# The last two of eight token tiles multiplied from two fp16 parts, with another order of work in the last stage

## The edit

The products of tiles 6 and 7 are made from fp16. ScalarE writes the transposed hidden values rounded to fp16, VectorE writes the remainder, also fp16, and both parts are multiplied by an fp16 copy of the weights, which ScalarE makes once. The scale is no longer applied in the move but in a combining step on VectorE. These two products have banks 0 and 1 of their own. The bias and x of the two tiles stand beside them in the same banks, and ScalarE copies them to SBUF first.

For tiles 3, 4 and 5 VectorE moves the second half of the transpose. In TensorE's order product 5 now stands ahead of the last `sum_found`. The order of the steps of the search is different on all engines, and the calls of GpSimd, ScalarE and TensorE are shown here only in part.

```diff
+        def split_bank(t):
+
+            return bank(t - (T - 2))[:, 0:D]
+
+        def begun_bank(t):
+
+            return out_bank(t) if t < T - 2 else bank(t - (T - 2))[:, D:2 * D]
+
         found_at = bank(4)[0:1, 0:1]
+        DVE_MOVES = (3, 4, 5)
+        ACT_MOVES = [(t, part) for t in range(T) for part in range(2) if not (part and t in DVE_MOVES)]
         CHECKED = ((0, 1), (2, 3), (4, 5), (6, 7))
-        BEFORE_CHECK = (0, 3, 7, 11)
+        BEFORE_CHECK = (0, 1, 3, 5)
...
+        tfin_h = w1qT[:, :, :].rearrange("p k n -> p (k n)").rearrange("p (f d) -> p f d", f=FT)
...
+        hT_hi, hT_lo = [probs[:, 2:4, 512 * j:512 * j + 512].bitcast(FP16) for j in range(2)]
+        x4 = yT[:, 1, 0:2 * D].rearrange("p (i d) -> p i d", i=2)
...
             first_guess(0)
+            ln1(4)
+            first_guess(1)
...
+            act.wait_ge(tern_ready, 6)
+            nc.scalar.activation(tfin_h, tfin[:, :, :], ACT.Copy).then_inc(tern_ready, 1)
 
...
-                nc.scalar.activation(hT[:, t % 2, half], hidden_banks(t)[:, half], ACT.Copy,
-                                     scale=sfin[:, 0:1]).then_inc(hT_act, 1)
+                if t < T - 2:
+                    nc.scalar.activation(hT[:, t % 2, half], hidden_banks(t)[:, half], ACT.Copy,
+                                         scale=sfin[:, 0:1]).then_inc(hT_act, 1)
+                else:
+                    nc.scalar.activation(hT_hi[:, t % 2, half], hidden_banks(t)[:, half], ACT.Copy).then_inc(hT_act, 1)
+
+            def move_begun(t):
+
+                act.wait_ge(begun, t - (T - 2) + 1)
+                nc.scalar.activation(x4[:, t % 2, :], begun_bank(t), ACT.Copy).then_inc(begun_moved, 1)
 
             def final_hat(t):
 
                 act.wait_ge(x4_shift, t + 1)
-                nc.scalar.activation(xh[:, t, :], out_bank(t), ACT.Identity, bias=ne2[:, t:t + 1],
+                x4_at = out_bank(t) if t < T - 2 else x4[:, t % 2, :]
+                nc.scalar.activation(xh[:, t, :], x4_at, ACT.Identity, bias=ne2[:, t:t + 1],
                                      scale=rs2[:, t:t + 1]).then_inc(x4_hat, 1)
 
...
             count(7, 3)
-            move_hT(4, 0)
-            move_hT(4, 1)
-            count(6, 4)
+            final_hat(3)
             count(7, 4)
-            final_hat(3)
-            move_hT(5, 0)
-            move_hT(5, 1)
+            move_begun(6)
+            move_hT(6, 0)
             final_hat(4)
-            move_hT(6, 0)
             move_hT(6, 1)
-            final_hat(5)
+            move_begun(7)
             move_hT(7, 0)
             move_hT(7, 1)
+            final_hat(5)
             final_hat(6)
 
...
+            def move_hT(t):
+
+                dve.wait_ge(hT_ready, 2 * t + 2)
+                if t >= 2:
+                    dve.wait_ge(out_ready, t - 1)
+                dve.tensor_scalar(hT[:, t % 2, 512:1024], hidden_banks(t)[:, 512:1024], sfin[:, 0:1], None,
+                                  ALU.mult).then_inc(hT_dve, 1)
+
+            def rest_hT(t, part):
+
+                half = slice(512 * part, 512 * part + 512)
+                dve.wait_ge(hT_act, ACT_MOVES.index((t, part)) + 1)
+                dve.tensor_tensor(hT_lo[:, t % 2, half], hidden_banks(t)[:, half], hT_hi[:, t % 2, half],
+                                  ALU.subtract).then_inc(hT_rest, 1)
+
             def last_stats(t):
                 dve.wait_ge(out_ready, t + 1)
-                step(dve.bn_stats(st2[:, t, :], out_bank(t)))
+                if t >= T - 2:
+                    dve.wait_ge(begun_moved, t - (T - 2) + 1)
+                    step(dve.scalar_tensor_tensor(out=x4[:, t % 2, :], in0=split_bank(t), scalar=sfin[:, 0:1],
+                                                  in1=x4[:, t % 2, :], op0=ALU.mult, op1=ALU.add))
+                step(dve.bn_stats(st2[:, t, :], out_bank(t) if t < T - 2 else x4[:, t % 2, :]))
                 dve.bn_aggr(mv2[:, t, :], st2[:, t, :]).then_inc(x4_stats, 1)
 
             def last_final(t):
                 dve.wait_ge(x4_rstd, T)
-                step(dve.tensor_scalar(xh[:, t, :], out_bank(t), mv2[:, t, 0:1], rs2[:, t:t + 1], ALU.subtract, ALU.mult))
+                step(dve.tensor_scalar(xh[:, t, :], x4[:, t % 2, :], mv2[:, t, 0:1], rs2[:, t:t + 1], ALU.subtract, ALU.mult))
                 step(dve.tensor_tensor(fin_g[:, t, :], xh[:, t, :], r("gamma"), ALU.mult))
                 dve.wait_ge(x1b_ready, T)
                 dve.tensor_tensor(fin[:, t, :], fin_g[:, t, :], x1b[:, t, :], ALU.add).then_inc(fin_last, 1)
...
             last_stats(2)
-            threshold(4)
-            eight_below(5)
-            threshold(5)
+            move_hT(3)
             any_row(2)
             keep(4)
             keep(5)
             last_stats(3)
+            move_hT(4)
             eight_below(6)
+            move_hT(5)
+            threshold(6)
+            last_stats(4)
             eight_below(7)
-            threshold(6)
             threshold(7)
-            last_stats(4)
             any_row(3)
             keep(6)
             keep(7)
             last_stats(5)
+            rest_hT(6, 0)
+            rest_hT(6, 1)
+            rest_hT(7, 0)
+            rest_hT(7, 1)
             last_stats(6)
             last_stats(7)
...
-                    pe.wait_ge(hT_act, BEFORE_CHECK[b])
+                    pe.wait_ge(hT_act, ACT_MOVES.index((BEFORE_CHECK[b], 0)) + 1)
...
+            def wait_moved(t, part):
+
+                if (t, part) in ACT_MOVES:
+                    pe.wait_ge(hT_act, ACT_MOVES.index((t, part)) + 1)
+                else:
+                    pe.wait_ge(hT_dve, DVE_MOVES.index(t) + 1)
+
             def transpose_hidden(t):
                 pe.wait_ge(hid_ready, t + 1)
                 for part in range(2):
                     if 1 <= t < T - 1:
-                        pe.wait_ge(hT_act, 2 * t - 1 + part)
+                        wait_moved(t - 1, part)
                     for f in range(FT // 2 * part, FT // 2 * (part + 1)):
                         ins = nc.tensor.transpose(hidden_banks(t)[:, P * f:P * f + P], hidden[:, t % 2, P * f:P * f + P],
                                                   ident[:, :])
@@ -1674,17 +1734,36 @@
                     pe.wait_ge(x2T_moved, KD * (group(T - 1) + 1))
                 elif t == 1:
                     pe.wait_ge(ln_stats, T)
+                elif t < T - 2:
+                    pe.wait_ge(x4_hat, t - 1)
                 else:
-                    pe.wait_ge(x4_hat, t - 1)
-                nc.tensor.matmul(out_bank(t), sel3[:, :], bout3[:, :], start=True, stop=False)
+                    pe.wait_ge(z_relu, T - 1)
+                nc.tensor.matmul(begun_bank(t), sel3[:, :], bout3[:, :], start=True, stop=(t >= T - 2))
                 for part in (x2h, x2l):
                     for k in range(KD):
-                        nc.tensor.matmul(out_bank(t)[:, P * k:P * k + P], part[:, k, P * t:P * t + P], ident_h[:, :],
+                        ins = nc.tensor.matmul(begun_bank(t)[:, P * k:P * k + P], part[:, k, P * t:P * t + P], ident_h[:, :],
                                          start=False, stop=False, skip_group_check=True)
+                if t >= T - 2:
+                    ins.then_inc(begun, 1)
+
+            def last_product_split(t):
+
+                pe.wait_ge(z_relu, T)
+                pe.wait_ge(begun_moved, t - (T - 2) + 1)
+                for j, src in enumerate((hT_hi, hT_lo)):
+                    for part in range(2):
+                        if j == 0:
+                            wait_moved(t, part)
+                        else:
+                            pe.wait_ge(hT_rest, 2 * (t - (T - 2)) + part + 1)
+                        for f in range(FT // 2 * part, FT // 2 * (part + 1)):
+                            ins = nc.tensor.matmul(split_bank(t), src[:, t % 2, P * f:P * f + P], tfin_h[:, f, :],
+                                                   start=(j == 0 and f == 0), stop=(j == 1 and f == FT - 1))
+                ins.then_inc(out_ready, 1)
 
             def last_product(t):
                 for part in range(2):
-                    pe.wait_ge(hT_act, 2 * t + part + 1)
+                    wait_moved(t, part)
                     for f in range(FT // 2 * part, FT // 2 * (part + 1)):
                         ins = nc.tensor.matmul(out_bank(t), hT[:, t % 2, P * f:P * f + P], tfin[:, f, :],
                                                start=False, stop=(f == FT - 1))
@@ -1697,22 +1776,22 @@
             synapse(0)
             transpose_x2(2)
             synapse(1)
+            synapse(2)
             transpose_x2(4)
-            synapse(2)
             synapse(3)
+            transpose_x2(6)
             synapse(4)
-            transpose_x2(6)
+            synapse(5)
+            synapse(6)
             keep_warm(WARM_FIRST, 5)
             sum_found(0)
-            synapse(5)
+            begin_out(0)
             transpose_hidden(0)
-            begin_out(0)
```

(168 more changed lines are left out.)

## The computation

```python
z = x_flat @ ternary_quant(W_syn).T + b_syn          # 1024 x 1024
k = max(1, int(N * (1.0 - TARGET_SPARSITY)))         # 102 of 1024
topv, _ = jax.lax.top_k(z, k)
thresh = topv[:, -1:]
hidden = jnp.where(z >= thresh, jax.nn.relu(z), 0.0)
out = hidden @ ternary_quant(W_out).T + b_out        # 1024 x 256
return layernorm(x + out, gamma, beta)
```

## The kernel as it stood

| | before |
|---|---|
| median of 3 runs, us | 229.57 (228.28 to 230.41) |
| profiled execution, its own time, us | 229.69 |
| its span, us | 227.9 |
| PE busy in the span | 190.8 us (84%) |
| PEld busy | 117.4 us (52%) |
| DVE busy | 159.2 us (70%) |
| ACT busy | 157.4 us (69%) |
| POOL busy | 126.1 us (55%) |
| mean granted TensorE clock | 0.973 |

### Profiler output for the unedited kernel

One profiled execution on the slowest core, in us unless ns is written; L12 is line 12 of the kernel. 1 busy time (PEld: TensorE's weight loads), 2 busy tenths in 40 slices (PEclk: granted clock), 3 DMA queues, 4 the chain that ended last, 5 costly groups with the idle time before them and its releaser, 6 DMA issues.

```text
span 227.9 us, 3796 instructions
## 1 busy us (share of the span) xinstructions
PE 190.8 (84%) x1315; PEld 117.4 (52%) x1315; DVE 159.2 (70%) x316; ACT 157.4 (69%) x260; POOL 126.1 (55%) x230
## 2 busy tenths in 40 slices
PE   4999999797879999797987987778769796897990
PEld 2856566542444545452245554333335675676780
DVE  1457897789877777679988968574658586678313
ACT  3186987899748686066959332589999999883430
POOL 7104967829900005607910954576586675877983
PEclk9999999999999999999999999979799999799998
DMA  6899800000000000000000000000000000000112
GB/s 204 298 388 401 282 1 3 0 3 0 3 0 3 0 3 3 0 0 0 3 1 0 0 4 0 0 0 0 0 1 4 0 0 0 4 0 24 46 46 69
DMA packets 6675, 10.23 MB, mean 45 GB/s; under 512 B 640, under 2 KB 5504, under 8 KB 6528
## 3 DMA queue, kind: packets, MB, share of 16 engines
q1 hardware_dynamic: 6656, 9.99, 12.3%
HBM read 8.94 MB, written 1.05 MB: 44 GB/s over the span
## 4 chain that ended last, share of the span: by engine, by line
PE 44%; DVE 28%; ACT 17%; issue 7%; POOL 2%; POOLq 0%; ACTq 0%; DVEq 0%
PE banks L1689 9%; ACT vaug L830 8%; PE banks L1385 6%; PE banks L1433 4%; DVE gmax L1160 4%; PE banks L1465 3%; PE banks L1354 3%; PE banks L1389 3%; DVE early L1176 2%; ACT stacks L820 2%; PE banks L1417 2%; PE banks L1648 2%; DVE s L1001 2%; PE banks L1401 2%; ACT probs L839 2%
## 5 line engine op out<-in xcount | busy, mean ns | idle before, releaser
L717 ACT ACTIVATE probs<-banks,nbound 128x1024 f32<-128x1024 f32 x32 | 34.2, 1122 | 9.9 <-PE banks L1417 9.6
L830 ACT ACTIVATE vaug<-stacks,nt 128x1024 bf16<-128x1024 f32 (+1 forms) x32 | 33.2, 1049 | 1.7 <-POOL nt L567 1.7
L1689 PE MATMUL banks<-wfin,probs 128*128 128x256 f32 x128 | 31.2, 399 | 0.4 <-ACT probs L839 0.3
L1689 PEld LDWEIGHTS banks<-wfin,probs 128*128 128x128 f32 x128 | 24.8, 199 | 4.7 <-ACT probs L839 1.0
L1354 PE MATMUL banks<-ident_h 128*128 128x512 f16 x79 | 24.7, 448 | 2.9 <-DVE ident_h L931 2.9
L567 POOL TENSOR_SCALAR nt<-signs,plan,ntb 128x1 f32<-128x1 f32 x24 | 13.2, 552 | 9.3 <-ACT vaug L830 9.1
L1433 PE MATMUL banks<-probs,vaug 128*32 128x256 f32 x256 | 17.1, 385 | 0.2 <-ACT probs L717 0.2
L1385 PE MATMUL banks<-wqkv,xnT 128*128 128x512 f32 x32 | 16.0, 623 | 0.0
L1232 DVE SCALAR_TENSOR_TENSOR w1s<-stacks,tpos 128x1024 f32<-128x1024 f32 x8 | 10.2, 1276 | 7.3 <-POOL tpos L576 7.3
L1354 PEld LDWEIGHTS banks<-ident_h 128*128 128x128 f16 x79 | 8.5, 116 | 12.2 <-issue 5.6
L1417 PE MATMUL banks<-stacks 64*128 64x256 f16 x128 | 12.6, 274 | 2.6 <-ACT probs L717 1.4
(11 more groups left out here) (215 smaller groups left out, 493.8 us busy)
## 6 DMA issues: line engine op xcount, KB each, us to landing
row<-in_rows SPq DMA_DIRECT2D x1, 1536.0 KB, 10.5
xs<-in_x SPq DMA_DIRECT2D x4, 256.0 KB, 6.5
w1s<-in_w SPq DMA_DIRECT2D x1, 1024.0 KB, 12.8
w2s<-in_w SPq DMA_DIRECT2D x1, 1024.0 KB, 9.8
wsyn<-in_wsyn_t SPq DMA_DIRECT2D x1, 1024.0 KB, 11.3
wfin<-in_wout_t SPq DMA_DIRECT2D x1, 1024.0 KB, 13.7
out_x<-late SPq DMA_DIRECT2D x8, 128.0 KB, 1.7
wqkv<-in_w_qkv SPq DMA_DIRECT2D x1, 768.0 KB, 5.7
```

Of the source, the lines that this page charges most:

```text
L717: nc.scalar.activation(probs[:, u % 4, :], pairs[u % 2][:, :], ACT.Exp, bias=nbound[:, 0:1], scale=DH ** -0.5 / QK_SCALE ** 2).then_inc(ex ...
L830: nc.scalar.activation(junk[:, len(counts) % 8, COLUMNS[i]], zp[:, t, COLUMNS[i]], ACT.Sign, bias=at, accum_out=signs[:, t, i:i + 1]).then ...
L1689: ins = nc.tensor.matmul(out_bank(t), hT[:, t % 2, P * f:P * f + P], tfin[:, f, :], start=False, stop=(f == FT - 1))
```

## Forecast, written ahead of the run

The prediction took the kernel's end as one chain through all engines, 17.0 us. It counted 5.7 us saved there, 1.5 us lost to product 5 and the rest as nothing: 4.2 us less, 225.4 us, range 222.5 to 228.8.

## Measured

Change in run time: +1.1%.

The changed kernel takes 231.87 us (median of 20 runs, 229.86 to 232.49), the kernel before 229.56 us (20 runs, 227.34 to 230.41). The ratio is 1.0106, with a 95% interval of 1.0081 to 1.0131: it is slower by about 1.1%, or 2.4 us.

What follows compares the result with a forecast made beforehand.

Steps and rivals of the forecast that it cites:

- the reordering ahead of the last check, apart from product 5: Search stage up to the last check: new order of steps on the engines, counted as nothing.
- The half moves on VectorE: Search, tiles 3, 4 and 5: taking 1.9 us off ScalarE helps about as much as it costs VectorE; counted as nothing.
- Product 5 ahead of the last check: TensorE's order at the last check: product 5, 3.65 us, may hold the check back; charged 1.5 us.
- The prediction's way to a slower kernel: Last check and search: product 5 costs 3.65 us, half moves delay thresholds; 231.3 us; slower by over 1% had 0.09.
- The end behind the last check: Chain from last check to VectorE's end: fp16 products and moves end it at 220.1 instead of 225.8, 5.7 us less.
- the last remainder on VectorE: Behind the last check: masks, transposes and ScalarE's moves to 215.4, then half of a 1.25 us mask, to 216.0.
- the price of a product: Products of tiles 6 and 7 on TensorE: 16 fp16 matmuls of 256 columns cost about 1.85 us instead of 3.73.
- The last product: End of the kernel on TensorE: the last matmuls take 0.5 us behind VectorE's last remainder.
- From the end of the last product to VectorE's end: End of the kernel: combining step of 0.45 us, then the old tail of 3.1 us.
- the old tail: Steps behind the combining step to VectorE's last result: taken over unchanged at 3.1 us.

Runs made afterwards that it cites:

- GpSimd fed earlier: Against the fp16 parts alone: ScalarE normalizes tile 4 ahead of tile 6's bank copy and first move, GpSimd adds beta for tiles 6 and 7 earlier; 227.59 us, ratio 0.9940.

## Review

### Why the prediction was wrong

**The main cause.** 225.4 us was forecast and 231.87 measured, because the first check of thresholds is held back on TensorE. The new order places `synapse(6)` and ten warming matmuls ahead of the sum of the first check. `synapse(6)` needs the fp16 remainder of x for tiles 6 and 7, which VectorE makes only after the search steps `eight_below` of tiles 0 and 1. TensorE stood idle for 5 us until that remainder was there at 164.5, and its granted clock was 0.72 of full in the 10 us from 165 on. `synapse(6)` and the warming matmuls then took 7.4 us, and the sum came 5.8 us after the thresholds were there, at 171.91 instead of 166.16. VectorE was busy for only 2.4 of those 10 us, ScalarE for 5.9 and GpSimd for 4.0. With that one call moved behind the check, the changed kernel took 228.16 us instead of 231.87, at a ratio of 0.9988 to the kernel before. With `synapse(5)` and `synapse(6)` put ahead of the check in the kernel before, it took 234.05 instead of 229.53 in the same rounds.

How much of the 5.8 us the slow clock adds can be estimated: at 0.22 us a matmul `synapse(6)` takes about 2.2 us, and ten warming matmuls took 2.3 us at full clock in the kernel with the call moved, together 4.5 instead of 7.4. So about half of the loss is the work that stands ahead of the sum and about half is the clock. The slow clock alone costs nothing at the check: with the call moved `synapse(6)` began at half speed too, behind the sum.

**The step that failed.** The prediction counted the reordering ahead of the last check, apart from product 5, as nothing, and gave no reason from the order itself. The new order cost 7.6 us up to the first check: 5.7 from the held sum and 1.9 because the search reaches the first two thresholds later. 2.3 us of it was won back up to the last check, which came 40.0 us behind the first instead of 42.3. That goes with the synapse done early: with it moved behind the check this stretch took 42.9 us.

**The half moves on VectorE.** They were forecast to help ScalarE about as much as they cost VectorE. The runs agree within their noise: with ScalarE making all moves the changed kernel took 231.89 us, at a ratio of 1.0170 to the kernel before (1.0085 to 1.0255), where the changed kernel has 1.0106 (1.0081 to 1.0131).

**Product 5 ahead of the last check.** It was charged with 1.5 us for holding the check back. It did not: it ended at 211.3, and the last threshold came at 211.7. What held that check was VectorE, which did the statistics of tile 4 ahead of the last search step and waited 1.27 us for product 4. In the old order of the search, with the fp16 parts, the same place of product 5 did delay the check, by 2.4 us, and did not change the kernel's time (228.24 against 227.59 us, ratios 0.9943 and 0.9940). The prediction's way to a slower kernel, 231.3 us, put that down to product 5 and to the half moves: it named nearly the right time by the wrong path, by luck.

**The end behind the last check.** A saving of 5.7 us was forecast, and 3.1 was measured (17.2 to 14.1 us). Up to the last remainder on VectorE the sum was right: 7.45 us from the check forecast, 7.3 measured. So was the price of a product, 1.85 us forecast and 1.9 measured. Two terms were mis-sized:

- The last product was to end 0.5 us behind the last remainder. It ended 2.4 us behind it, because TensorE took the transposes of tile 7 first, and slowly. The 16 transposes took 3.33 us after an idle of 1.6 us, at a granted clock of 0.57, and 1.92 us at a clock of 1.00 in the kernel with the fp16 parts alone. Both products then ran back to back for 3.8 us.
- From the end of the last product to VectorE's end, 3.55 us was forecast and 4.3 measured. VectorE's scaling and gain of tile 7 took 0.81 and 0.91 us, where they had taken 0.56 and 0.44. GpSimd worked on tile 6 at the same time. For the scaling this is not the only candidate, since it now reads SBUF and no longer a bank.

**Where the fp16 gain went.** With the fp16 parts alone, in the orders of the kernel before and without half moves on VectorE, the kernel took 228.05 us, at a ratio of 0.9998 to before. Tile 7's statistics were finished 3.7 us sooner, but VectorE then waited 4.09 us for GpSimd, whose queue held the work of earlier tiles ahead of the last inverse square root. The forecast had carried the old tail over as a constant, though it was short only because GpSimd had just finished: in the kernel before it had been idle for only 0.2 us when it began tile 7's inverse square root, so statistics that come 3.7 us sooner meet its queue. With GpSimd fed earlier the kernel took 227.59 us, which is not clear of noise, so that relieving the queue brings the 3.7 us back is not shown. How the 3.1 us that the whole change does gain at the end divide between product 5's place, GpSimd's new order and the fp16 parts was not isolated.

### What to carry to other kernels

In an engine's fixed order, look for each item at when its input exists, not only at what it costs: a filler that waits for a late input, put ahead of a small step on which all other engines wait, delays that step by all of the filler's work that is left when the step could start, and here that work ran at the slower clock that the idle time had left. When a product on the last path gets shorter, follow the queue of every engine that has a step behind it, since its backlog may become the end. A forecast should call a reordering neutral only after it has read what each moved call waits for.

### What the runs showed of the hardware

- TensorE's clock: after an idle of 4.97 us the 512-column fp16 matmuls of `synapse(6)` stood 0.43 us apart instead of 0.22, the ratio of its two levels (1.2 and 2.4 GHz), and the granted clock was 0.72 from 165 to 175 us and 1.00 in the 10 us behind that. The Trainium skill, "TensorE: Matmul & The Clock Gate", section "What's actually happening", says that the throttled state is the default and that activity releases it; this trace agrees. Ten warming matmuls did not prevent it in either place. Behind the wait they were slowed themselves, to 3.2 us. Ahead of it, in the changed kernel with `synapse(6)` behind the check, they took 2.3 us, and after 6.17 us of idle the matmuls stood 0.43 us apart all the same.
- VectorE beside GpSimd: VectorE's two-input operation of 256 columns took 0.90 us while GpSimd ran a sum of two SBUF tiles, and 0.42 us in before, where GpSimd had nothing left to do. The next such operation in the same trace of after, begun when GpSimd's sum was over, took 0.42 us too. The other way round, GpSimd's one-column operation took 1.38 us when it began 0.04 us behind VectorE's two-input search operation, and 0.34 us just before. The Trainium skill, "SBUF — State Buffer", section "SBUF: two separate sides", says that a VectorE operation with two SBUF inputs and a GpSimd operation that reads SBUF shut each other out for a whole instruction. The lengths here fit this only roughly: 0.61 us until GpSimd's sum ended and 0.42 for the operation would make 1.03, and 0.90 was measured. No run took GpSimd's work away to show it. The timeline of after:

```profile
158.11 1.29 DVE L1259 SCALAR_TENSOR_TENSOR w1s<-stacks,tpos 128x1024 f32<-128x1024 f32 x1 [5.27 <-POOL tpos L593]
158.15 1.38 POOL L584 TENSOR_SCALAR nt<-signs,plan,ntb 128x1 f32<-128x1 f32 x1
...
224.53 0.72 POOL L611 TENSOR_TENSOR late<-xr,wsyn 128x256 f32<-128x256 f32 x1
224.64 0.90 DVE L1332 TENSOR_TENSOR xr<-xb,row 128x256 f32<-128x256 f32 x1
225.57 0.42 DVE L1334 TENSOR_TENSOR late<-xr,wsyn 128x256 f32<-128x256 f32 x1
```

- The start of the last stage moved from one profiled execution to another, between 136.97 and 139.78 us over all kernels here. It was 136.97 and 139.67 us for two that differ only in the place of product 5, far behind that start. Kernels that differ by 1% are compared from a common mark in the trace, or by many runs.
